# A fused decoder layer: its 72 expert steps written out, with each ninth step of two single blocks

### What does this kernel compute?

```python
# x: 32 x 128 x 128; E = 16 experts, TOP_K = 4, F = 512
logits = -dist2(x, keys) + x @ rw.T + rb
topv, topi = jax.lax.top_k(logits, TOP_K)
w = jax.nn.softmax(topv, axis=-1)
hidden = jax.nn.gelu(jnp.einsum('bld,efd->blef', x, w1) + b1, approximate=False)
exp_out = jnp.einsum('blef,edf->bled', hidden, w2) + b2
fused = jnp.sum(w[..., None] * take(exp_out, topi), axis=2)
```

### What was edited?

All 72 steps are written out, without loops. The order is now eight units, each of eight pair steps and one step of two single blocks. The weights lie in one tensor by expert, 4 KB a partition, so that one DMA copies an expert's weights: SP copies those of a unit's two single blocks into fixed places of buffers that the steps don't use, after the unit's third row load, and PE reads them there. A single block is turned by one transposing DMA. There are nine row buffers (eight before), six result buffers (four) and three hidden buffers (four). In the mixer some semaphores are merged (`dt_prep`, `dt_log`, `dt_split` and `adt_full` into `dt_done`, `masks` and `mixer_low` into `masks_and_mixer`), with the same order of work; this part of the diff is not shown.

```diff
-ROWS_RING, Y_RING, HID_RING = 8, 4, 4
+UNITS = 8
+PAIRS_UNIT = PAIRS // UNITS
+STEPS_UNIT = PAIRS_UNIT + 1
+STAGED = 4
+ROWS_RING, Y_RING, HID_RING = 9, 6, 3
...
-        w1_hi = sb("w1_hi", [P, E, NF, P], F16)
-        w1_lo = sb("w1_lo", [P, E, NF, P], F16)
-        w2_16 = sb("w2_16", [P, E, NF, 2, D], F16)
+        w_all = sb("w_all", [P, E, 4 * FF], F16)
+        def w_views(w):
+            lead = "p e" if len(w.shape) == 3 else "p"
+            cut = (lambda a, b: w[:, :, a:b]) if len(w.shape) == 3 else (lambda a, b: w[:, a:b])
+            return (cut(0, FF).rearrange(f"{lead} (f m) -> {lead} f m", m=P),
+                    cut(FF, 2 * FF).rearrange(f"{lead} (f m) -> {lead} f m", m=P),
+                    cut(2 * FF, 4 * FF).rearrange(f"{lead} (f a m) -> {lead} f a m", a=2, m=D))
+        w1_hi, w1_lo, w2_16 = w_views(w_all[:, :, :])
...
+        staged = [rows[n // 2][:, :, :, :].rearrange("p t k w -> p (t k w)")[:, n % 2 * 2 * FF:(n % 2 + 1) * 2 * FF].bitcast(F16)
+                  for n in range(STAGED)]
...
+        def two_experts(j):
+            return j % STEPS_UNIT == STEPS_UNIT - 1
+        def rows_loaded(j):
+            return sum(32 * (HALVES if two_experts(n) else 1) for n in range(j % ROWS_RING, j + 1, ROWS_RING))
+        def parts_landed(j):
+            return 16 * HALVES * (j // Y_RING + 1)
+        def staged_at(j):
+            n = j // STEPS_UNIT * HALVES % STAGED
+            return staged[n:n + HALVES]
+        def read_unit(u, engine):
+            pairs = read_experts(PAIRS_UNIT // WORD * u, PAIRS_UNIT, engine)
+            at, k = divmod(PAIRS + HALVES * u, WORD)
+            word = read_plan(step_words, at, 1, engine, E ** WORD - 1)[0]
+            return [[e] for e in pairs] + [[(word >> (4 * (k + n))) & (E - 1) for n in range(HALVES)]]
...
-            def load_step(b, at):
-                both = rows_dram[bass.ds(at, STEP), 0:D].bitcast(F16).rearrange("r (a d) -> r a d", a=2)
-                sp.dma_start(xgT[b][:, :, :], both, transpose=True).then_inc(sem(f"xg_loaded{b}"), 16)
-                sp.dma_start(row_wd[b], rows_dram[bass.ds(at, STEP), W_COL:ROW_W].rearrange("(i p) w -> p i w", p=P)
-                             ).then_inc(sem(f"xg_loaded{b}"), 16)
-            def load_rows(first):
-                at = read_plan(step_row, first, ROWS_RING, SPE, E * REGION)
-                for b in range(ROWS_RING):
-                    if not isinstance(first, int):
-                        q, n = b % Y_RING, ROWS_RING // Y_RING * (i - 1) + b // Y_RING + 1
-                        sp.wait_ge(sem(f"parts_sent{q}"), 16 * HALVES * n)
-                    load_step(b, at[b])
-            load_rows(0)
-            with sp.Fori(1, PAIRS // ROWS_RING) as i:
-                load_rows(ROWS_RING * i)
-            def load_singles(b0):
-                at = read_plan(step_row, PAIRS + HALVES * b0, ROWS_RING, SPE, E * REGION)
-                for n in range(ROWS_RING):
-                    b, i = b0 + n // HALVES, n % HALVES
-                    if i == 0:
-                        sp.wait_ge(sem(f"parts_sent{b % Y_RING}"), 16 * HALVES * ((PAIRS - ROWS_RING + b) // Y_RING + 1))
-                    for hl in range(2):
-                        half = rows_dram[bass.ds(at[n], P), hl * D // 2:(hl + 1) * D // 2].bitcast(F16)
-                        sp.dma_start(xgT[b][:, hl, i * P:(i + 1) * P], half, transpose=True
-                                     ).then_inc(sem(f"xg_loaded{b}"), 16)
-                    sp.dma_start(row_wd[b][:, i, :], rows_dram[bass.ds(at[n], P), W_COL:ROW_W]
-                                 ).then_inc(sem(f"xg_loaded{b}"), 16)
-            for b0 in range(0, ROWS_RING, ROWS_RING // HALVES):
-                load_singles(b0)
+            def load_block(j, cols, at):
+                r, n = j % ROWS_RING, len(range(STEP)[cols])
+                halves = rows_dram[bass.ds(at, n), 0:D].bitcast(F16).rearrange("r (a d) -> r a d", a=2)
+                sp.dma_start(xgT[r][:, :, cols], halves, transpose=True).then_inc(sem(f"xg_loaded{r}"), 16)
+                sp.dma_start(row_wd[r][:, cols.start // P:cols.stop // P, :],
+                             rows_dram[bass.ds(at, n), W_COL:ROW_W].rearrange("(i p) w -> p i w", p=P)
+                             ).then_inc(sem(f"xg_loaded{r}"), 16)
+            def load_unit(u):
+                at = read_plan(step_row, PAIRS_UNIT * u, PAIRS_UNIT, SPE, E * REGION)
+                single_at = read_plan(step_row, PAIRS + HALVES * u, HALVES, SPE, E * REGION)
+                single_ex = read_unit(u, SPE)[-1]
+                for b in range(STEPS_UNIT):
+                    j = STEPS_UNIT * u + b
+                    if j >= ROWS_RING:
+                        sp.wait_ge(sem(f"parts_sent{(j - ROWS_RING) % Y_RING}"), parts_landed(j - ROWS_RING))
+                    if not two_experts(j):
+                        load_block(j, slice(0, STEP), at[b])
+                    else:
+                        for h in range(HALVES):
+                            load_block(j, slice(h * P, (h + 1) * P), single_at[h])
+                    if b == 2:
+                        for e, place in zip(single_ex, staged_at(j)):
+                            sp.dma_start(place, w_all[:, bass.ds(e, 1), :].rearrange("p e w -> p (e w)")
+                                         ).then_inc(sem(f"w_staged{u % 2}"), 16)
+            for u in range(UNITS):
+                load_unit(u)
...
-            with pool.Fori(0, STEPS // ROWS_RING) as i:
-                for b in range(ROWS_RING):
-                    send_parts(ROWS_RING * i + b, b)
+                                            y_s[j % Y_RING][:, h, :], None, bounds_check=limit, oob_is_err=False
+                                            ).then_inc(sem(f"parts_sent{j % Y_RING}"), 16)
+            for j in range(STEPS):
+                send_parts(j)
...
-            def gelus(j, b, ex):
-                p = b % 2
+            def gelus(j, ex):
+                p = j % 2
                 wait(act, "hid_low", 2 * (j - 1))
                 for f in range(NF):
                     act.wait_ge(sem("up"), 2 * j + f // 2 + 1)
-                    hb = banks[2 + 2 * p + f // 2]
-                    act.activation(hid[p][:, f, :], hb[:, (f % 2) * STEP:(f % 2 + 1) * STEP], ACT.Gelu,
-                                   bias=b1_s[:, bass.ds(ex, 1), f:f + 1].rearrange("p e f -> p (e f)"),
-                                   scale=1.0 / W_SCALE).then_inc(sem("hidden"), 1)
-                    if f == 1:
-                        wait(act, "down", j - HID_RING + 1)
-                        act.wait_ge(sem("hidden"), NF * j + 2)
-                        act.activation(hid16[b % HID_RING][:, 0:2, 0, :], hid[p][:, 0:2, :], ACT.Copy
-                                       ).then_inc(sem("hid_high"), 1)
-            def gelus_mixed(j, b, ex):
-                p = b % 2
-                wait(act, "hid_low", 2 * (j - 1))
-                for f in range(NF):
-                    act.wait_ge(sem("up"), 2 * j + f // 2 + 1)
-                    for n in range(HALVES):
-                        at = (f % 2) * STEP + n * P
-                        ins = act.activation(hid[p][:, f, n * P:(n + 1) * P], banks[2 + 2 * p + f // 2][:, at:at + P],
-                                             ACT.Gelu, bias=b1_s[:, bass.ds(ex[n], 1), f:f + 1].rearrange(
-                                                 "p e f -> p (e f)"), scale=1.0 / W_SCALE)
+                    for n, e in enumerate(ex):
+                        width = STEP // len(ex)
+                        at = (f % 2) * STEP + n * width
+                        ins = act.activation(hid[p][:, f, n * width:(n + 1) * width],
+                                             banks[2 + 2 * p + f // 2][:, at:at + width], ACT.Gelu,
+                                             bias=b1_s[:, bass.ds(e, 1), f:f + 1].rearrange("p e f -> p (e f)"),
+                                             scale=1.0 / W_SCALE)
                     ins.then_inc(sem("hidden"), 1)
                     if f == 1:
                         wait(act, "down", j - HID_RING + 1)
                         act.wait_ge(sem("hidden"), NF * j + 2)
-                        act.activation(hid16[b % HID_RING][:, 0:2, 0, :], hid[p][:, 0:2, :], ACT.Copy
+                        act.activation(hid16[j % HID_RING][:, 0:2, 0, :], hid[p][:, 0:2, :], ACT.Copy
                                        ).then_inc(sem("hid_high"), 1)
-            def gelu_steps(first):
-                ex = read_experts(first, ROWS_RING, ACTE)
-                for b in range(ROWS_RING):
-                    gelus(first * WORD + b, b, ex[b])
             pad_experts(act, ACTE, E // 2)
             act.wait_ge(sem("plan"), N_PLAN)
-            gelu_steps(0)
-            with act.Fori(1, PAIRS // ROWS_RING) as i:
-                gelu_steps(ROWS_RING // WORD * i)
-            for b0 in range(0, ROWS_RING, ROWS_RING // HALVES):
```

(213 more changed lines are left out.)

40 lines of the change are left out of this document (15 added, 25 removed).

### What did one profiled run look like?

How to read it: one execution, slowest core, us unless ns; L and a number is a source line. 1 busy time by engine, 2 the same in 40 slices (tenths; PEclk the granted TensorE clock), 3 DMA queues, 4 the chain that set the end, 5 groups by cost and what they waited for, 6 DMA issues and landing times. The chain is left out here.

```text
span 664.2 us, 16017 instructions
## 1 busy us (share of the span) xinstructions
PE 533.0 (80%) x4603; PEld 451.6 (68%) x4604; DVE 408.5 (61%) x1120; ACT 344.1 (52%) x794; POOL 387.2 (58%) x414
## 2 busy tenths in 40 slices
PE   3999999899999999966202999999999997776541
PEld 3878888787878787754101988998898896555210
DVE  1854677586868686865580766766766673332465
ACT  0535556465656565543201877767777774441023
POOL 5133155768686868667772577777777764434122
PEclk9999999899999999996555999999999998997777
DMA  7022122304232232223194444333434422113872
GB/s 261 21 57 58 47 76 68 101 31 114 69 105 75 89 91 78 76 81 107 64 152 71 89 89 94 83 83 88 96 81 91 94 67 54 35 30 125 330 230 72
DMA packets 97980, 61.86 MB, mean 93 GB/s; under 512 B 71882, under 2 KB 84818, under 8 KB 96785
## 3 DMA queue, kind: packets, MB, share of 16 engines
q1 hardware_dynamic: 81474, 38.62, 23.1%
q0 software_dynamic: 8768, 17.07, 8.5%
q10 hardware_dynamic: 7696, 5.66, 3.3%
HBM read 28.49 MB, written 24.41 MB: 80 GB/s over the span
## 5 line engine op out<-in xcount | busy, mean ns | idle before, releaser
L618 POOL DMA_INDIRECT parts_dram<-arena x144 | 157.0, 1090 | 103.4 <-DVE arena L1218 62.4
L599 POOL DMA_INDIRECT rows_dram<-rows,pos x128 | 130.5, 1020 | 60.4 <-issue 35.3
L781 ACT ACTIVATE arena<-bank,b_s 128x256 f32<-128x256 f32 x256 | 105.9, 466 | 44.7 <-PE bank L1292 30.7
L1290 PE MATMUL bank<-arena,w_hi 128*128 128x256 f16 (+1 forms) x320 | 86.3, 270 | 47.7 <-DMA arena<-rows_dram 41.4
L1542 PE MATMUL bank<-w,arena 128*128 x576 | 116.1, 225 | 1.5 <-DVE arena L1209 0.9
L1543 PE MATMUL bank<-w,arena 128*128 x576 | 115.1, 225 | 0.1
L1544 PE MATMUL bank<-w,arena 128*128 x576 | 114.5, 224 | 0.0
L1218 DVE TENSOR_TENSOR arena<-bank,arena 128x256 f32<-128x256 f32 x72 | 30.6, 424 | 103.5 <-PE bank L1544 102.7
L1292 PE MATMUL bank<-arena,w_hi 128*128 128x256 f16 (+1 forms) x320 | 86.0, 269 | 0.0
L1291 PE MATMUL bank<-arena,w_lo 128*128 128x256 f16 (+1 forms) x320 | 85.7, 268 | 0.1
L1290 PEld LDWEIGHTS bank<-arena,w_hi 128*128 x320 | 31.9, 100 | 55.4 <-issue 52.0
(11 more groups left out here) (234 smaller groups left out, 1258.2 us busy)
## 6 DMA issues: line engine op xcount, KB each, us to landing
arena<-parts_dram SPq DMA_DIRECT2D x8, 1024.0 KB, 7.7
w_stage<-in_w1T_dram SPq DMA_DIRECT2D x16, 256.0 KB, 4.0
w_stage<-in_w2T_dram SPq DMA_DIRECT2D x16, 256.0 KB, 2.9
parts_dram<-arena POOLq DMA_INDIRECT x144
arena<-in_xT_dram SPq DMA_DIRECT2D x4, 512.0 KB, 6.8
xT_g<-in_xT_dram SPq DMA_DIRECT2D x8, 256.0 KB, 3.6
arena<-in_x_dram SPq DMA_DIRECT2D x8, 256.0 KB, 2.9
x_dram<-x ACTq DMA_DIRECT2D x8, 256.0 KB, 3.9
```

Of the source, the lines that this page charges most:

```text
L599: pool.indirect_dma_start(rows_dram, bass.IndirectOffsetOnAxis(ap=pos[p][:, n:n + 1], axis=0), rows[p][:, t, k, :], None).then_inc(sem(f"r ...
L618: pool.indirect_dma_start(parts_dram, bass.IndirectOffsetOnAxis(ap=dst, axis=0), y_s[b % Y_RING][:, i, :], None, bounds_check=limit, oob_i ...
L781: act.activation(hid[p][:, f, :], hb[:, (f % 2) * STEP:(f % 2 + 1) * STEP], ACT.Gelu, bias=b1_s[:, bass.ds(ex, 1), f:f + 1].rearrange("p e ...
L1290: mm(ps, lhi, rlo, start=start, stop=False)
```

### How long did it take before?

| what | value |
|---|---|
| time, median of 3 runs (lowest to highest) | 660.53 us (659.74 to 662.52) |
| the profiled execution: its own time, and its span | 666.01 us, 664.2 us |
| busy in the span: PE, DVE (VectorE), ACT (ScalarE), POOL (GpSimd) | 533.0, 408.5, 344.1, 387.2 us |
| mean granted TensorE clock, as a share of full speed | 0.913 |
| PE waits for `rows_dram` loads, 340 to 610 us | 41.4 us in 8 waits, the longest 29.1 |
| the same, 545 to 610 us | 12.3 us in 7 waits |
| SP waits until parts are sent, in the pair loop | 40.5 us in 41 waits |
| landing of one 1,024 KB DMA (`parts_dram` to SBUF) | 7.7 us |
| landing of one 256 KB DMA (weights from HBM) | 2.9 to 4.0 us |
| share of the 16 DMA engines, 400 to 540 us | about 0.4, at 88 GB/s |

### Faster or slower?

The edit saved 4.9% of the run time.

The kernel now takes 628.6 us (median of four, 626.13 to 631.21) against 661.4 us before in the same runs: 0.951 of the time before, 95% interval 0.945 to 0.956. The prediction was 633 us.

The account below looks back on a forecast made before the run. The prediction took SyncE to bound the singles' steps and PE the pairs', and all steps after the change: 660.5 - 36 + 8 + 2 = 634.5, taken as 633 us, with 621 to 647 in 8 of 10.

Parts of the forecast that it names:

- the sum: Whole kernel: 660.5 us less 36 saved in the expert stage, plus 8 and 2 for copies, 634.5, taken as 633.
- What holds the singles back is SyncE: Singles' steps: SyncE's transposing DMAs take 6.3 us a step of two, about 4.1 with two DMAs in place of four.
- PE's matmuls for a step of two singles carry the same columns as a pair's. So all 72 steps should run at PE's pace: Expert stage: singles' steps run as fast as pairs', 203 us in place of 239, saving 36 us.
- The 2.86 us a step of the pair stage: Pair stage: ScalarE's 35 instructions, five a step, make seven steps in 20 us, 2.86 us each.
- PE bounds it: Pair stage: PE sets the pace, busy 19.27 of 20 us at full clock.
- forecast 71 x 2.86 = 203 us: Expert stage after the change: 71 step intervals at 2.86 us each, in place of 239 us.
- Writing the steps out should cost PE little: Expert steps: writing them out costs PE little, as the first eight were written out before; no size given.
- forecast 36: Expert stage: the saving in us when all 72 steps run at PE's pace, 203 us in place of 239.
- SyncE's budget, 21.7 of 25.7 us a unit,: A unit's loads and copies: SyncE needs 21.7 us, below PE's 25.7 us for nine steps.
- The copies, 8 us and 2 us at the start,: Weight copies in SyncE's queue: stalls of 1 us a unit, 8 us in all, plus 2 us at the first unit.
- The strongest way to the other side, 6 us a unit: Each copy delays row loads and result writes; PE stands 48 us in all, giving 672 us; chance of slower 0.06.

### Why the prediction held, and which of its steps failed

The range and the direction held: 628.6 us lies between 621 and 647, with a saving of 32.8 us where 28 were forecast. But the sum came out through errors that cancelled. The steps' clock is a subtraction that VectorE does once a step; "the stage" is the time from the first to the last of the 72. It shrank by 32.5 us (239.0 to 206.5 us). Each term below is the difference between the stages of two kernels, the second with one more part of the change:

| part of the change | stage, us | gives, us | time, as a share of before |
|---|---|---|---|
| kernel before | 239.0 | | 1 |
| each single block turned by one transposing DMA | 226.0 | 13.0 | 0.981 |
| all steps written out, singles last | 215.1 | 10.9 | 0.960 |
| nine row, six result, three hidden buffers | 213.1 | 2.0 | 0.955 |
| single blocks among the pairs | 216.6 | -3.5 | 0.965 |
| singles' weights at fixed places (copied in two units alone) | 203.4 | 13.2 | 0.947 |
| the copies of the other six units: the change | 206.5 | -3.1 | 0.951 |

The second term takes in the weights' layout in one tensor and the mixer's merged semaphores; the fifth has the copies of two units in it. The looped pair steps took 185.6 to 186.0 us in three profiles, so they repeat well; the steps of singles scatter more (4.0 to 6.7 us in the kernel with one DMA a block), and a term is good to perhaps 2 us, an estimate. The shares of the time put the loops nearer 14 us and the order nearer -7. The 39.8 us between the two profiled spans are more than the 32.8 us between the medians: the profiled execution of before took 666.0 us against its median of 661.4, that of after 626.1 against 628.6. What of them lies outside the stage is 3.1 us in its start, which lay anywhere between 361.5 and 365.6 us in kernels with the same work ahead of it, and 4.2 us behind its last step, where kernels with the weights copied and the singles among the pairs took 54.7 to 57.0 us and all others 57.9 to 59.6.

**The main cause**: the eight steps of single blocks took 6.7 us each before, (604.65 - 551.22) / 8 by VectorE's subtractions, where a pair takes 2.76 us, because of two limits one behind the other, and the change took away both. SyncE's four transposing and two plain DMAs a step were the first (6.3 us), and halving the transposing ones alone gave 13.0 us. Behind it, TensorE itself needed 5.0 us for such a step. With fixed places for the weights and the singles last, two such steps came 2.79 and 2.80 us apart before SyncE fell behind, and the stage shrank by 8.6 us (213.1 to 204.5 us; 0.955 to 0.944 of the time before); among the pairs, where SyncE's loads are spread over nine steps, it shrank by 13.2 us. The third part was the loops, 10.9 us.

**"What holds the singles back is SyncE"** was half of it. That a transposing DMA takes 1.2 us of SyncE whatever its size was read rightly from the rows, and so was the 4.1 us to which one DMA a block would bring a step: with fixed weights as well, the steps came 4.0 us apart. But with the one DMA alone they stopped at 5.0 us, and PE waited for rows only 0.8 us.

**"PE's matmuls for a step of two singles carry the same columns as a pair's. So all 72 steps should run at PE's pace"** is the step that failed. Columns are not what bounds a step of two experts whose weights are at addresses known only at run time: three matmuls of 128 columns started 0.25 us apart from the next three, in place of 0.17 us from fixed places, at full clock. The trace before showed it (4.6 to 4.9 us a step between waits), and the sum didn't ask what the copied weights were worth. The changed kernel with the weights read in place has a stage 10.1 us longer (0.965 of the time before against 0.951). Why the run-time addresses cost this is open: in a pair step they cost nothing (0.17 us for three as well).

**The 2.86 us a step of the pair stage** were misread. They came from counting ScalarE's instructions in 20 us; by VectorE's subtractions eight steps took 23.84 us, or 2.98 each: 2.76 us, with one interval of 4.3 and one of 2.98 us at each turn of the loop. So "PE bounds it" was right inside a turn alone. The changed kernel with copies in two units alone takes 25.5 to 25.7 us for a unit of nine steps behind those two, 2.84 a step: 2.76 us, and 3.4 to 3.6 us at each unit's end. The forecast 71 x 2.86 = 203 us so met the 203.4 us of that kernel by luck, since what was read as PE's pace in the loops is nearly the mean of the written-out unit.

**"Writing the steps out should cost PE little"** was right and missed the gain. Written out, with the old buffers, eight steps take 22.39 us in place of 23.85, and seven turns of 1.46 us are 10.2 of the 10.9 us. About 5 of these us were in the forecast 36 unseen, as 239 us holds the pairs' true 185.6 us and 203 us holds them at 63 x 2.86 = 180.2. The Trainium skill (Advanced Engine Details and Errata, Control Flow Timing) gives 51 ns for an unconditional branch and 108 ns for a compare-and-branch. The loop's turn costs over ten times that here, 1.46 us, so the branch itself is not the price. The trace shows what TensorE does there: in the kernel with one DMA a block it waits 0.73 us for ScalarE at a turn (453.74 us), and its next twelve multiplications by w2 take 0.25 to 0.37 us for three, in place of 0.17. Why, the runs don't show. Both kernels read the plan once in eight steps; the looped one's TensorE reads three words of it each time, the written-out one's two.

**SyncE's budget, 21.7 of 25.7 us a unit,** was too small: it measured 25.5 of 26.2 us. Some transposing DMAs take 1.5 to 2.1 us instead of 1.2, and between two units, where SyncE reads the plan, lie 1.6 us. The margin that the prediction counted on doesn't exist: putting back the second transposing DMA of each block cost 16.4 us of stage (222.9 us; 0.971 of the time before against 0.951).

**The copies, 8 us and 2 us at the start,** were put too high. Those of six units cost about 3.1 us of stage, not 6. Those of the first two cost about as much again, an estimate from intervals: with these copies alone the first three are 9.2 us together against 7.1 without copies, and one of the second unit is 3.7 in place of 2.76 us. That makes some 6 us in place of 10. The strongest way to the other side, 6 us a unit, didn't come near. The 4 us of the copies, and a unit without copies that runs a little faster than nine times 2.86 us, are most of what the stage gave beyond the sum's 26 us.

Open: whether the order among the pairs is needed to hide the copies. Alone it gave nothing (singles last with fixed weights: 204.5 us of stage, 0.944; among the pairs with two copies: 203.4 us, 0.947), and singles last with real copies, 1 MB a step, wasn't tried. In both of these kernels the singles multiply by other experts' weights of the same size, so they measure time alone.

### What carries over to other kernels?

Where a stage is slow and an engine waits in it, ask for the busy engine's own pace between its waits too: taking the first limit away only uncovers the second. Count an issuing engine's DMAs, not their bytes: a transposing DMA cost 1.2 us of SyncE for 128 rows as for 256, and an engine that issues without pause leaves no room for "one more". Before calling a mean interval an engine's pace, look at single intervals; a longer one at each turn of a loop is a cost that writing out can take away.

### What did the runs show of the hardware?

- Matmuls of 128 columns at full clock start 0.055 us apart (0.17 us for three) from fixed addresses, and from run-time ones in pair steps too; they start 0.083 us apart on average (0.25 us for three) in steps of two experts whose weights lie at run-time addresses.
- Pair steps, with 12 matmuls of 256 columns in each, keep 2.76 us though their weights too lie at run-time addresses; steps of two singles, with 24 of 128 columns and the same column count, take 5.0 us in a row.
- A turn of a loop over all engines, with eight steps in its body, cost 1.46 us more than the same steps written out.
- A transposing DMA took 1.2 us of SyncE for 128 rows and for 256, at times 1.5 to 2.1 us in after; a small plain one took 0.44 us.
- Two 512 KB copies within SBUF a unit raised the DMA share between 400 and 560 us from 0.48 to 0.63 and cost about half a microsecond a unit.
- In before, a step of two singles took TensorE 6.1 us after a wait of 2.21 us, with the granted clock at 0.51 on average from 598 to 604 us (1 is 2.4 GHz, 0.5 is 1.2 GHz), and 4.8 us at full clock.
